# Sum cubic and base on VectorE before the closing reduction: three PSUM slots in place of four in three of four RK4 stages

## The chip, the cores and the metric

The kernel runs on one core of a Trainium2 chip. The metric is the time of one execution on the device in microseconds (us). A core has five engines that run their own instruction streams in order and meet through semaphores: TensorE (PE; its weight loads are listed apart as PEld), VectorE (DVE), ScalarE (ACT), GpSimd (POOL) and SyncE (SP, which here only issues DMAs).

## What is computed

256 time steps of a coupled oscillator network are integrated with a fourth-order Runge-Kutta scheme (four stages a step, each with a 512 x 512 coupling product of a tanh), and each step's state goes through a feed-forward block (FFN). The reference, cut to that:

```python
def _derivative(q, p, drive, coupling, bias):
    i_couple = jnp.tanh(q) @ coupling.T
    dq = q - q ** 3 / 3.0 - p + drive + i_couple + bias
    dp = EPSILON * (q + ALPHA - BETA * p)
    return (dq, dp)

def _rk4_step(q, p, drive, coupling, bias):
    dq1, dp1 = _derivative(q, p, drive, coupling, bias)
    dq2, dp2 = _derivative(q + 0.5 * DT * dq1, p + 0.5 * DT * dp1, drive, coupling, bias)
    dq3, dp3 = _derivative(q + 0.5 * DT * dq2, p + 0.5 * DT * dp2, drive, coupling, bias)
    dq4, dp4 = _derivative(q + DT * dq3, p + DT * dp3, drive, coupling, bias)
    q_next = q + DT / 6.0 * (dq1 + 2 * dq2 + 2 * dq3 + dq4)
    p_next = p + DT / 6.0 * (dp1 + 2 * dp2 + 2 * dp3 + dp4)
    ...
# for each of the 256 steps; then, for the 8 x 256 states q:
x = fwht(x * SU_ug) / SCALE
x_up = x @ W_up.T * (Wscale_ug[:INTER] * SCALE)
x_gate = x @ W_gate.T * (Wscale_ug[INTER:] * SCALE)
x = jax.nn.silu(x_gate) * x_up
x = fwht(x * SU_dp) / SCALE
x = x @ W_down.T * (Wscale_dp * SCALE)
```

The state has 8 batches x 512 units; the FFN widens 512 to 2048 and comes back to 512.

## The kernel before

**Layout.** A state of 8 x 512 lies as a tile of 128 partitions x 32 columns (4 blocks of units x 8 batches). `r[:, i, :]` is the scaled state that enters stage i, i = 0 to 3. Its two column halves, x = 0 and x = 1, are handled apart.

**One stage of the recurrence.** ACT makes for each half a tanh in half precision (`t_parts`, L367, signal `thi_ready`) and one in full precision (`t_full`, L370, `tfull_ready`). DVE takes the rounding error of the first from their difference (`t_low`, L674, `tlo_ready`). PE multiplies with the coupling matrix, split into `c_hi` and `c_lo`: 16 matmuls with `c_lo` that need only the half-precision tanh, then 16 with `c_hi` (function `couple`, L470) that need the rounding errors too: the first four of them those of half 0, the next four those of half 1. After 8 of the 16 the outputs of half 0 are complete (`prod_ready[i][0]`), after 16 those of half 1. The products lie in two PSUM slots for each half. Two more slots, in the PSUM bank between, belong to both halves: `f_slot`, into which DVE writes the cubic term (`cubic`, L705: from the square that ACT makes, L377, times the state), and `base_slot`, into which DVE writes the linear rest (`base`, L725). Two reductions on DVE (`next_r`, L744), one for each half, add the four slots and so make the state of the next stage.

**The rest of the recurrence.** The linear parts that later stages need are made ahead: ACT scales them (`p_terms` L382, `r0_terms` L386, `r1_terms` L393, `p_from` L395 and L398), POOL adds them (L865 for stage 1's base, L871 for stage 2's, L876 for stage 3's, L880 to L888 for the second state variable p). `base` of stage 1, 2 and 3 waits for POOL's sum (`rest_ready`, `r0rest_ready`, `r1rest_ready`).

**The FFN beside it.** From step 19 on PE does, after each stage's 32 coupling matmuls, a fixed share of the FFN of 16 earlier steps: 5, 5, 9 and 5 matmuls of 128 columns in stages 0 to 3 (`gate_up`, L530), one of 512 columns in stages 0, 1 and 3 (`down`, L549), and in some stages Hadamard matmuls (`rotate`, L507): out of each 64 stages 16 have two of them and 8 have four. DVE and ACT have an FFN instruction in most stages (`hidden` L771 in stage 1, `hid_lo` L780 in stage 3).

**The order.** It is written out by hand: all 256 steps are unrolled, and each engine's stream is the order in which its functions are called. In a stage DVE does `t_low` of half 0, `base`, `t_low` of half 1, `cubic`, its FFN work, and the two reductions; stage 0 begins with a `clip` (L687). The reductions' operands:

```python
terms = [rec[:, o:o + 1024].rearrange("p (s c) -> p c s", s=4)[:, x * HW:(x + 1) * HW, :]
         for x, o in enumerate((0, 512))]
f_slot, base_slot = rec[:, 512:512 + SW], rec[:, 768:768 + SW]
```

Of the kernel before, what the change touches and what calls it, by code (L numbers as in the profile page):

```python
# [24 lines left out]
P = 128  # L25
# [97 lines left out]
def build(nc, x_state, x_rows, cond, coupling, w_up, w_gate, w_down, vectors, ws_down, hadamard,  # L123
          identity, out):
    with ExitStack() as ctx:
# [53 lines left out]
        q_sq = sb("q_sq", [P, 4, SW])  # L179
        p = sb("p", [P, SW])  # L180
# [29 lines left out]
        f_slot, base_slot = rec[:, 512:512 + SW], rec[:, 768:768 + SW]  # L210

        def half(ap, x):
            return ap[:, x * HW:(x + 1) * HW]
# [32 lines left out]
        def sem_set(name, *shape):  # L246
# [9 lines left out]
        sq_ready, fq_ready, base_ready = [  # L256
            sem_set(n, 4) for n in ("sq_ready", "fq_ready", "base_ready")]
# [80 lines left out]
        def _(act):  # L338
# [24 lines left out]
            def stage(s, now, at):  # L363
# [218 lines left out]
        def _(dve):  # L582
# [115 lines left out]
            def stage(s, now, at, u_at, first):  # L698
# [3 lines left out]
                def cubic():  # L702

                    dve.wait_ge(sq_ready[i], now)
                    dve.scalar_tensor_tensor(out=f_slot, in0=q_sq[:, i, :], scalar=CUBIC[i], in1=src,  # L705
# [3 lines left out]
                def base():  # L709

                    if i:
                        dve.wait_ge(r_ready[i][1], now)
# [12 lines left out]
                    dve.scalar_tensor_tensor(out=base_slot, in0=in0, scalar=scale, in1=in1,  # L725
                                             op0=ALU.mult, op1=ALU.add).then_inc(base_ready[i], 1)
# [10 lines left out]
            def next_r(s, now):  # L737
                i = s % 4
                for x in range(2):
                    dve.wait_ge(prod_ready[i][x], now)  # L740
                    if x == 0:
# [94 lines left out]
        def _(pool):  # L836
# [102 lines left out]
```

## Time and profile before

| | |
|---|---|
| median of three runs | 1592.71 us (1592.21 to 1593.55) |
| the profiled execution | 1592.55 us, its span 1590.8 us |
| PE busy | 1445.5 us (91%) |
| DVE busy | 1299.7 us (82%) |
| ACT busy | 1196.6 us (75%) |
| POOL busy | 504.3 us (32%) |

The span has three parts: 133.9 us of set-up (loading and splitting weights), 1024 stages of the recurrence up to 1546 us, of which the first 22 steps or so run without the FFN beside them, and a tail of some 45 us in which the FFN of the last steps is finished. In the middle part PE is shown busy nearly all the time, but matmuls are pipelined and the ends of their records are modelled, so that this alone doesn't say that PE is the limit.

### The profile page before, as it was taken

The numbers are of one execution on the slowest core, as the hardware profiler recorded it, in microseconds if no ns is written. First come the engines' busy times: TensorE is split into PE (matmuls) and PEld (weight loads), VectorE is DVE, ScalarE is ACT, GpSimd is POOL, SyncE is SP. The second block draws the span as 40 slices with busy tenths as digits, with TensorE's granted clock in tenths as the row PEclk, the third lists the DMA queues.
The fourth block names the chain that finished last, engine by engine and source line by source line (L and its number), as shares of the span: only waits on it lengthen the run. The fifth ranks groups of instructions, "written<-read, shape, count | busy, mean of one in ns | idle before, by whom it ended". The sixth has DMA issues, their size and how long they took to land.

```text
span 1590.8 us, 103543 instructions
## 1 busy us (share of the span) xinstructions
PE 1445.5 (91%) x40744; PEld 1288.6 (81%) x40744; DVE 1299.7 (82%) x7436; ACT 1196.6 (75%) x8762; POOL 504.3 (32%) x1545
## 2 busy tenths in 40 slices
PE   0035779999999999999999999999999999999999
PEld 0014668899899998989998999989999999989897
DVE  5988778888888888888888888888888888888873
ACT  2305778888888888888888888888888888888873
POOL 0552333333333333333333333333333333333320
PEclk9995559999999999999999999999999999999999
DMA  8200000000000000000000000000000000000000
GB/s 347 112 0 3 4 4 5 4 5 18 5 18 5 5 18 5 18 5 18 5 18 5 18 5 5 18 5 18 5 18 5 18 5 11 11 5 18 5 18 21
DMA packets 9469, 33.01 MB, mean 21 GB/s; under 512 B 914, under 2 KB 1170, under 8 KB 7827
## 3 DMA queue, kind: packets, MB, share of 16 engines
q1 hardware_dynamic: 8978, 26.40, 4.5%
q8 instruction: 318, 5.21, 1.3%
q14 instruction: 173, 1.41, 0.3%
HBM read 22.20 MB, written 4.19 MB: 17 GB/s over the span
## 4 chain that ended last, share of the span: by engine, by line
PE 86%; DVE 10%; ACT 2%; issue 1%; DMA 1%; SPq 0%; DVEq 0%; ACTq 0%
PE rec L470 52%; PE ps_gate L530 11%; PE ps_up L530 10%; PE ps_y L549 10%; PE ps_had L507 2%; DVE r L744 2%; ACT t_parts L367 1%; DVE peak L602 1%; DMA h<-in_hadamard 1%; DVE wd_buf L635 1%; DVE raw L635 1%; DVE t_parts L674 1%; PE ps_up L457 1%; DVE raw L634 1%; DVE wd_buf L634 1%
## 5 line engine op out<-in xcount | busy, mean ns | idle before, releaser
L367 ACT ACTIVATE t_parts<-r 128x16 f16<-128x16 f32 x2048 | 425.4, 208 | 318.0 <-DVE r L744 227.6
L470 PEld LDWEIGHTS rec<-t_parts,c_lo 128*128 128x128 f16 x16384 | 500.6, 96 | 173.2 <-ACT t_parts L367 127.5
L470 PE MATMUL rec<-t_parts,c_lo 128*128 128x32 f16 x16384 | 585.4, 178 | 39.0 <-ACT t_parts L367 37.5
L470 PE MATMUL rec<-t_parts,c_hi 128*128 128x32 f16 x16384 | 582.3, 178 | 1.5 <-DVE t_parts L674 0.2
L470 PEld LDWEIGHTS rec<-t_parts,c_hi 128*128 128x128 f16 x16384 | 497.1, 96 | 3.3 <-DVE t_parts L674 2.9
L744 DVE TENSOR_REDUCE r<-rec 128x16 f32<-128x64 f32 x2048 | 433.5, 224 | 80.2 <-PE rec L470 34.8
L674 DVE TENSOR_TENSOR t_parts<-t_full,t_parts 128x16 f16<-128x16 f32 x2048 | 359.5, 176 | 148.0 <-ACT t_full L370 144.8
L370 ACT ACTIVATE t_full<-r 128x16 f32<-128x16 f32 x2048 | 408.9, 200 | 0.0
L865 POOL TENSOR_TENSOR p_terms<-p_terms,track 128x96 f32<-128x96 f32 x256 | 98.9, 386 | 303.3 <-ACT p_terms L382 303.3
L549 PE MATMUL ps_y<-wd_buf,hid_hi 128*128 128x512 f16 x512 | 193.7, 379 | 0.2 <-ACT hid_hi L407 0.2
L871 POOL TENSOR_TENSOR r_rest<-p_terms,r_terms 128x96 f32<-128x96 f32 x256 | 99.3, 388 | 228.2 <-ACT r_terms L386 221.7
L377 ACT ACTIVATE q_sq<-r 128x32 f32<-128x32 f32 x768 | 163.9, 213 | 0.0
L705 DVE SCALAR_TENSOR_TENSOR rec<-q_sq,r 128x32 f32<-128x32 f32 x768 | 153.7, 200 | 0.9
L876 POOL TENSOR_TENSOR r_rest<-r_rest,r_terms 128x64 f32<-128x64 f32 x256 | 81.3, 318 | 225.9 <-ACT r_terms L393 220.1
L382 ACT ACTIVATE p_terms<-p 128x32 f32<-128x32 f32 x1024 | 146.1, 213 | 0.0
L530 PE MATMUL ps_gate<-xh_hi,wg_lo 128*128 128x128 f16 x1024 | 140.4, 218 | 0.0
L530 PE MATMUL ps_gate<-xh_lo,wg_hi 128*128 128x128 f16 x1024 | 140.3, 218 | 0.0
L530 PE MATMUL ps_up<-xh_hi,wu_lo 128*128 128x128 f16 x1024 | 137.3, 218 | 0.0
L386 ACT ACTIVATE r_terms<-r_clip 128x32 f32<-128x32 f32 x768 | 115.6, 213 | 0.0
L885 POOL TENSOR_TENSOR p_raw<-p_acc,p_from 128x32 f32<-128x32 f32 x256 | 64.5, 252 | 145.3 <-DVE rec L705 145.3
L725 DVE SCALAR_TENSOR_TENSOR rec<-r,r_rest 128x32 f32<-128x32 f32 x512 | 99.0, 193 | 0.5 <-issue 0.5
L530 PE MATMUL ps_up<-xh_hi,wu_hi 128*128 128x128 f16 x1024 | 98.7, 219 | 0.0
(89 smaller groups left out, 2228.9 us busy)
## 6 DMA issues: line engine op xcount, KB each, us to landing
track<-in_w_up SPq DMA_DIRECT2D x1, 4096.0 KB, 15.2
wd_buf<-in_w_gate SPq DMA_DIRECT2D x1, 4096.0 KB, 23.3
raw<-in_w_down SPq DMA_DIRECT2D x1, 4096.0 KB, 27.6
track<-in_x_state SPq DMA_DIRECT2D x1, 4096.0 KB, 12.1
x_res<-in_x_rows SPq DMA_DIRECT2D x16, 256.0 KB, 3.4
out_rows<-y_sb SPq DMA_DIRECT2D x16, 256.0 KB, 2.1
raw<-in_coupling SPq DMA_DIRECT2D x1, 1024.0 KB, 5.6
h<-in_hadamard SPq DMA_DIRECT2D x1, 64.0 KB, 14.8
```

Of the source, the lines that this page charges most:

```text
L367: act.activation(t_parts[:, i % 2, 2 * x:2 * x + 2, 0, :], half(r[:, i, :], x).rearrange("p (k b) -> p k b", b=B), ACT.Tanh, scale=AQ[i] / ...
L370: act.activation(half(t_full[:, :], x), half(r[:, i, :], x), ACT.Tanh, scale=AQ[i] / S).then_inc(tfull_ready[i][x], 1)
L377: act.activation(q_sq[:, i, :], src, ACT.Square, scale=(AQ[i] / 3) ** 0.5 * AQ[i] / S).then_inc(sq_ready[i], 1)
L382: act.activation(p_terms[:, f, :], p[:, :], ACT.Copy, scale=factor).then_inc(pterms_ready, 1)
L386: act.activation(r0_terms[:, f, :], r_clip[:, :], ACT.Copy, scale=factor).then_inc(r0terms_ready, 1)
L470: done = pe.matmul(wide[h][:, 0:copies, 0:moving, o:o + B], w[:, kt, a * P:(a + 1) * P], src.broadcast_to((P, copies, moving, B)), start=( ...
L530: last = pe.matmul(bank[:, 0:ROWS], w[:, kt * INTER + i * P:kt * INTER + (i + 1) * P], (xh_hi, xh_lo)[b][:, c % 2, kt, :], start=(m % 12 = ...
L549: last = pe.matmul(ps_y[c % 2][:, :], (hid_hi, hid_hi, hid_lo)[x][:, :], (wd_hi, wd_lo, wd_hi)[x][:, i * N:(i + 1) * N], start=(i == 0 and ...
L674: dve.tensor_tensor(t_parts[:, i % 2, 2 * x:2 * x + 2, 1, :], half(t_full[:, :], x).rearrange("p (k b) -> p k b", b=B), t_parts[:, i % 2, ...
L705: dve.scalar_tensor_tensor(out=f_slot, in0=q_sq[:, i, :], scalar=CUBIC[i], in1=src, op0=ALU.subtract, op1=ALU.mult, reverse0=True).then_in ...
L744: dve.tensor_reduce(half(r[:, (i + 1) % 4, :], x), terms[x], AX.X, ALU.add).then_inc(r_ready[(i + 1) % 4][x], 1)
L871: pool.tensor_tensor(r0_rest[:, :, :], p_terms[:, 1:4, :], r0_terms[:, :, :], ALU.add).then_inc(r0rest_ready, 1)
```

## The change

In stages 1, 2 and 3:

- the square moves from ACT (L377) to DVE, as the first DVE instruction of the stage; ACT keeps the square of stage 0;
- `base` comes second, ahead of `t_low` of half 0, and writes into a new SBUF tile `base_sb` in place of PSUM;
- `cubic` comes between the two `t_low` and writes into a new SBUF tile `cubic_sb`;
- a new DVE instruction, `joint`, adds the two after the second `t_low` and writes the sum into PSUM, once for each half, next to that half's two product slots;
- the reductions read three slots (48 elements for each partition) in place of four (64), and wait for `joint_ready` in place of `fq_ready` and `base_ready`;
- POOL's first wait in the stage is for `joint_ready` in place of `fq_ready`.

Stage 0 is as before: `f_slot`, `base_slot` and four slots.

```diff
+        terms3 = [rec[:, o:o + 768].rearrange("p (s c) -> p c s", s=3)[:, x * HW:(x + 1) * HW, :]
+                  for x, o in enumerate((0, 768))]
+        joint_slots = rec[:, 512:512 + 2 * (256 + HW)].rearrange("p (x c) -> p x c", x=2)[:, :, 0:HW]
...
                 src = r[:, i, :]
                 if i == 0:
                     act.wait_ge(rclip_ready, now)
-                    src = r_clip[:, :]
-                act.activation(q_sq[:, i, :], src, ACT.Square,
-                               scale=(AQ[i] / 3) ** 0.5 * AQ[i] / S).then_inc(sq_ready[i], 1)
-                if i == 0:
+                    act.activation(q_sq[:, i, :], r_clip[:, :], ACT.Square,
+                                   scale=(AQ[i] / 3) ** 0.5 * AQ[i] / S).then_inc(sq_ready[i], 1)
...
+                def square():
+
+                    dve.wait_ge(r_ready[i][1], now)
+                    dve.scalar_tensor_tensor(out=q_sq[:, i, :], in0=src,
+                                             scalar=AQ[i] * (AQ[i] / S) ** 2 / 3, in1=src,
+                                             op0=ALU.mult, op1=ALU.mult).then_inc(sq_ready[i], 1)
...
+                def joint():
+
+                    dve.wait_ge(fq_ready[i], now)
+                    dve.wait_ge(base_ready[i], now)
+                    dve.tensor_tensor(joint_slots, cubic_sb[:, :].rearrange("p (x c) -> p x c", x=2),
+                                      base_sb[:, :].rearrange("p (x c) -> p x c", x=2),
+                                      ALU.add).then_inc(joint_ready[i], 1)
 
                 if i == 0:
                     clip(now, first)
-                t_low(i, 0, now)
-                base()
-                t_low(i, 1, now)
-                cubic()
+                    t_low(i, 0, now)
+                    base(base_slot)
+                    t_low(i, 1, now)
+                    cubic(f_slot)
+                else:
+                    square()
+                    base(base_sb[:, :])
+                    t_low(i, 0, now)
+                    cubic(cubic_sb[:, :])
+                    t_low(i, 1, now)
+                    joint()
...
-                dve.tensor_reduce(half(r[:, (i + 1) % 4, :], x), terms[x], AX.X,
-                                  ALU.add).then_inc(r_ready[(i + 1) % 4][x], 1)
+                    elif x == 0:
+                        dve.wait_ge(joint_ready[i], now)
+                    dve.tensor_reduce(half(r[:, (i + 1) % 4, :], x), (terms3 if i else terms)[x],
+                                      AX.X, ALU.add).then_inc(r_ready[(i + 1) % 4][x], 1)
...
-                pool.wait_ge(fq_ready[i], now)
+                pool.wait_ge(joint_ready[i] if i else fq_ready[i], now)
```

What stands in a row on DVE in a stage 1 of the middle part, from the end of the reductions of stage 0 to the reductions of stage 1 (`tfull_ready_1_0` is stage 1, half 0). Before:

```order
L674 TENSOR_TENSOR t_parts<-t_full,t_parts 128x2x8 [waits tfull_ready_1_0]
L725 SCALAR_TENSOR_TENSOR rec<-r_clip,p_terms 128x32 [waits rest_ready,r_ready_1_1]
L674 TENSOR_TENSOR t_parts<-t_full,t_parts 128x2x8 [waits tfull_ready_1_1]
L705 SCALAR_TENSOR_TENSOR rec<-q_sq,r 128x32 [waits sq_ready_1]
L771 SCALAR_TENSOR_TENSOR hid<-ps_up,uscale,sil 128x128
L744 TENSOR_REDUCE r<-rec 128x16 [waits base_ready_1,fq_ready_1,prod_ready_1_0]
L744 TENSOR_REDUCE r<-rec 128x16 [waits prod_ready_1_1]
```

Two `t_low` stand first and third. The same place in the changed kernel:

```order
L710 SCALAR_TENSOR_TENSOR q_sq<-r 128x32 [waits r_ready_1_1]
L735 SCALAR_TENSOR_TENSOR base_sb<-r_clip,p_terms 128x32 [waits rest_ready]
L679 TENSOR_TENSOR t_parts<-t_full,t_parts 128x2x8 [waits tfull_ready_1_0]
L717 SCALAR_TENSOR_TENSOR cubic_sb<-q_sq,r 128x32 [waits sq_ready_1]
L679 TENSOR_TENSOR t_parts<-t_full,t_parts 128x2x8 [waits tfull_ready_1_1]
L742 TENSOR_TENSOR rec<-cubic_sb,base_sb 128x2x16 [waits base_ready_1,fq_ready_1]
L798 SCALAR_TENSOR_TENSOR hid<-ps_up,uscale,sil 128x128
L771 TENSOR_REDUCE r<-rec 128x16 [waits joint_ready_1,prod_ready_1_0]
L771 TENSOR_REDUCE r<-rec 128x16 [waits prod_ready_1_1]
```

The first `t_low` (L679) has moved from the first place to the third, behind the square and the base, which waits for POOL's `rest_ready`; the second has moved from the third place to the fifth, behind the cubic. Stages 2 and 3 are moved in the same way, with `r0rest_ready` and `r1rest_ready` in the base.

POOL, from the sum for stage 1 to the p of the next step, before:

```order
L865 TENSOR_TENSOR p_terms<-p_terms,track 128x96 [waits pterms_ready,fq_ready_0]
L871 TENSOR_TENSOR r_rest<-p_terms,r_terms 128x96 [waits r0terms_ready,rest_ready,fq_ready_1]
L876 TENSOR_TENSOR r_rest<-r_rest,r_terms 128x64 [waits r1terms_ready,r0rest_ready,fq_ready_2]
L880 TENSOR_TENSOR p_acc<-r_rest,p_from 128x32 [waits r1rest_ready,pfrom2_ready]
L885 TENSOR_TENSOR p_raw<-p_acc,p_from 128x32 [waits pacc_ready,pfrom3_ready,fq_ready_3]
```

and in the changed kernel:

```order
L892 TENSOR_TENSOR p_terms<-p_terms,track 128x96 [waits pterms_ready,fq_ready_0]
L898 TENSOR_TENSOR r_rest<-p_terms,r_terms 128x96 [waits r0terms_ready,rest_ready,joint_ready_1]
L903 TENSOR_TENSOR r_rest<-r_rest,r_terms 128x64 [waits r1terms_ready,r0rest_ready,joint_ready_2]
L907 TENSOR_TENSOR p_acc<-r_rest,p_from 128x32 [waits r1rest_ready,pfrom2_ready]
L912 TENSOR_TENSOR p_raw<-p_acc,p_from 128x32 [waits pacc_ready,pfrom3_ready,joint_ready_3]
```

The order on POOL is the same; three waits for a cubic have become waits for a joint. The sum that stage 1's base needs (L865, now L892) is released by ACT's `p_terms` and by stage 0's cubic, as before.

## Rows read from the trace of the kernel before

**Rows 1.** Chain that ended last, whole span, share by engine (the page).

```profile
PE 86%; DVE 10%; ACT 2%; issue 1%; DMA 1%; SPq 0%; DVEq 0%; ACTq 0%
```

**Rows 2.** Busy us (instructions) of each engine by stretch, then TensorE's granted clock.

```profile
133.90:240.00 106.10, 80.36 (x2469) 71.41 (x2466) 81.72 (x507) 81.83 (x610) 33.86 (x113) 0.54 0.01 4
...
320.00:1546.00 1226.00, 1224.11 (x35449) 1107.52 (x35447) 1024.89 (x6397) 1009.44 (x7610) 403.21 (x1337) 1.00 0.04 11
```

**Rows 3.** Timeline of DVE, one step: start us, duration us, line, out<-in, [idle before].

```profile
876.60 0.43 DVE L744 TENSOR_REDUCE r<-rec 128x16 f32<-128x64 f32 x2
877.21 0.17 DVE L674 TENSOR_TENSOR t_parts<-t_full,t_parts 128x16 f16<-128x16 f32 x1 [0.18 <-ACT t_full L370]
877.31 0.19 DVE L725 SCALAR_TENSOR_TENSOR rec<-r_clip,p_terms 128x32 f32<-128x32 f32 x1
877.42 0.17 DVE L674 TENSOR_TENSOR t_parts<-t_full,t_parts 128x16 f16<-128x16 f32 x1
877.54 0.20 DVE L705 SCALAR_TENSOR_TENSOR rec<-q_sq,r 128x32 f32<-128x32 f32 x1
877.65 0.35 DVE L771 SCALAR_TENSOR_TENSOR hid<-ps_up,uscale,sil 128x128 f32<-128x128 f32 x1
877.96 0.43 DVE L744 TENSOR_REDUCE r<-rec 128x16 f32<-128x64 f32 x2
...
880.26 0.20 DVE L705 SCALAR_TENSOR_TENSOR rec<-q_sq,r 128x32 f32<-128x32 f32 x1
...
880.68 0.43 DVE L744 TENSOR_REDUCE r<-rec 128x16 f32<-128x64 f32 x2
881.14 0.18 DVE L687 TENSOR_SCALAR r_clip<-r 128x32 f32<-128x32 f32 x1
```

**Rows 4.** Timeline of ACT in the same stage 1.

```profile
876.86 0.21 ACT L367 ACTIVATE t_parts<-r 128x16 f16<-128x16 f32 x1 [0.23 <-DVE r L744]
...
877.19 0.20 ACT L370 ACTIVATE t_full<-r 128x16 f32<-128x16 f32 x1
877.30 0.21 ACT L377 ACTIVATE q_sq<-r 128x32 f32<-128x32 f32 x1
```

**Rows 5.** Timeline of PE's weight loads at the start of the next coupling product.

```profile
877.13 0.48 PEld L470 LDWEIGHTS rec<-t_parts,c_lo 128*128 128x128 f16 x16 [0.19 <-ACT t_parts L367]
```

**Rows 6.** Timeline of POOL in the same stage 1 and the same step's stage 3.

```profile
876.78 0.39 POOL L865 TENSOR_TENSOR p_terms<-p_terms,track 128x96 f32<-128x96 f32 x1 [1.05 <-ACT p_terms L382]
...
880.54 0.25 POOL L885 TENSOR_TENSOR p_raw<-p_acc,p_from 128x32 f32<-128x32 f32 x1 [0.55 <-DVE rec L705]
```

**Rows 7.** Timeline of DVE in a stage 1 in which POOL's sum came late.

```profile
337.81 0.43 DVE L744 TENSOR_REDUCE r<-rec 128x16 f32<-128x64 f32 x2 [0.21 <-PE rec L470]
338.42 0.28 DVE L674 TENSOR_TENSOR t_parts<-t_full,t_parts 128x16 f16<-128x16 f32 x1 [0.19 <-ACT t_full L370]
338.77 0.20 DVE L725 SCALAR_TENSOR_TENSOR rec<-r_clip,p_terms 128x32 f32<-128x32 f32 x1
338.88 0.17 DVE L674 TENSOR_TENSOR t_parts<-t_full,t_parts 128x16 f16<-128x16 f32 x1
338.97 0.19 DVE L705 SCALAR_TENSOR_TENSOR rec<-q_sq,r 128x32 f32<-128x32 f32 x1
339.07 0.34 DVE L771 SCALAR_TENSOR_TENSOR hid<-ps_up,uscale,sil 128x128 f32<-128x128 f32 x1
339.41 0.42 DVE L744 TENSOR_REDUCE r<-rec 128x16 f32<-128x64 f32 x2
```

**Rows 8.** Timeline of POOL in that same late stage 1.

```profile
338.28 0.38 POOL L865 TENSOR_TENSOR p_terms<-p_terms,track 128x96 f32<-128x96 f32 x1 [1.34 <-ACT p_terms L382]
```

**Rows 9.** Reductions by shape on DVE: count | busy us, mean ns | idle before.

```profile
L744 DVE TENSOR_REDUCE r<-rec 128x16 f32<-128x64 f32 x2048 | 433.5, 224 | 80.2 <-PE rec L470 34.8
...
L602 DVE TENSOR_REDUCE peak<-track 128x1 f32<-128x8192 f32 x1 | 8.7, 8680 | 0.0
```

**Rows 10.** Timeline of DVE: reductions of two stages with four Hadamard matmuls each.

```profile
760.48 0.43 DVE L744 TENSOR_REDUCE r<-rec 128x16 f32<-128x64 f32 x2 [0.27 <-PE rec L470]
...
761.90 0.43 DVE L744 TENSOR_REDUCE r<-rec 128x16 f32<-128x64 f32 x2
```

More of the change, by code:

```diff
@@ L179, in build @@
         q_sq = sb("q_sq", [P, 4, SW])
+        cubic_sb = sb("cubic_sb", [P, SW])
+        base_sb = sb("base_sb", [P, SW])
         p = sb("p", [P, SW])
@@ L254, in build @@
                                        "prod_ready")]
-        sq_ready, fq_ready, base_ready = [
-            sem_set(n, 4) for n in ("sq_ready", "fq_ready", "base_ready")]
+        sq_ready, fq_ready, base_ready, joint_ready = [
+            sem_set(n, 4) for n in ("sq_ready", "fq_ready", "base_ready", "joint_ready")]
         rclip_ready, p_ready, qhi_ready, qlo_ready = [
@@ L700, in stage, with cubic, base @@
                 src = r_clip[:, :] if i == 0 else r[:, i, :]
-                def cubic():
+                def square():
[3 more added lines that the diff above has]
+                                             op0=ALU.mult, op1=ALU.mult).then_inc(sq_ready[i], 1)
+                def cubic(out):
                     dve.wait_ge(sq_ready[i], now)
-                    dve.scalar_tensor_tensor(out=f_slot, in0=q_sq[:, i, :], scalar=CUBIC[i], in1=src,
+                    dve.scalar_tensor_tensor(out=out, in0=q_sq[:, i, :], scalar=CUBIC[i], in1=src,
                                              op0=ALU.subtract, op1=ALU.mult,
                                              reverse0=True).then_inc(fq_ready[i], 1)
-                def base():
-                    if i:
-                        dve.wait_ge(r_ready[i][1], now)
+                def base(out):
                     if i == 0:
@@ L724, in base @@
                         in0, scale, in1 = r[:, 2, :], R2_TO_3, r1_rest[:, 0, :]
-                    dve.scalar_tensor_tensor(out=base_slot, in0=in0, scalar=scale, in1=in1,
+                    dve.scalar_tensor_tensor(out=out, in0=in0, scalar=scale, in1=in1,
                                              op0=ALU.mult, op1=ALU.add).then_inc(base_ready[i], 1)
+                def joint():
[4 more added lines that the diff above has]
+                                      ALU.add).then_inc(joint_ready[i], 1)
                 if i == 0:
                     clip(now, first)
-                t_low(i, 0, now)
-                base()
-                t_low(i, 1, now)
-                cubic()
+                    t_low(i, 0, now)
[9 more added lines that the diff above has]
+                    joint()
                 if i == 2:
@@ L740, in next_r @@
                     dve.wait_ge(prod_ready[i][x], now)
-                    if x == 0:
+                    if x == 0 and i == 0:
                         dve.wait_ge(fq_ready[i], now)
                         dve.wait_ge(base_ready[i], now)
-                    dve.tensor_reduce(half(r[:, (i + 1) % 4, :], x), terms[x], AX.X,
-                                      ALU.add).then_inc(r_ready[(i + 1) % 4][x], 1)
+                    elif x == 0:
+                        dve.wait_ge(joint_ready[i], now)
+                    dve.tensor_reduce(half(r[:, (i + 1) % 4, :], x), (terms3 if i else terms)[x],
+                                      AX.X, ALU.add).then_inc(r_ready[(i + 1) % 4][x], 1)
             def down_low(n, x):
```

## The prediction

> **What bounds the kernel now.** The page's chain of waits comes first. It puts 86% of the span on PE [rows 1], and the busy time by stretch shows PE busy for 1224 of the 1226 us of the middle part, at the full granted clock [rows 2]. Read alone, this says that TensorE is the limit and that no edit on VectorE matters. But ends of matmuls are modelled, so I looked at who waits inside one stage, in the timelines of the engines. I count from the start of a pair of reductions, at 876.60 [rows 3]. ACT starts the tanh of half 0 at 0.26 and the full-precision tanh of half 1 at 0.59 (it ends at 0.79) [rows 4]. DVE starts the first `t_low` at 0.61, the base at 0.71, the second `t_low` at 0.82, the cubic at 0.94, `hidden` at 1.05, and the next reductions at 1.36 [rows 3]. The next `c_lo` weights are loaded at 0.53, 0.06 after ACT's first tanh has ended at 0.47, and their wait is put down to that tanh [rows 4, 5].
>
> So a stage is a ring: reductions, tanh, `t_low`, matmuls, reductions. PE fills its wait with FFN matmuls almost exactly, which is why it looks full. Whether the second `t_low` lies on that ring shows where POOL's sum for stage 1 is late. There the base doesn't start at 0.71 but at 0.96, just after POOL's end, the second `t_low` starts at 1.07 in place of 0.82, and the next reductions at 1.60 in place of 1.36 [rows 7, 8]. A delay of 0.25 at `t_low` became 0.24 at the reductions. There are eight such stages in the trace, one every 176 us or so; one stands here. So the second `t_low` has practically no slack, and what makes it late is paid in full.
>
> **What the change removes.** Each reduction of stages 1 to 3 reads 48 elements for each partition in place of 64. One over 64 takes 224 ns, one over 8192 takes 8680 ns [rows 9]; that is (8680 - 224) / 8128 = 1.04 ns an element, so 16 elements are 17 ns. Of a pair, the first one's 17 ns lie on the ring (the second begins when PE's last matmuls are done). Bounds: 0, if the fixed part rules, and some 0.03. I take 0.02 a stage, three stages a step.
>
> ACT loses three squares of 0.21 a step [rows 4]. They stand behind the four tanh and nobody on the ring but the cubic waits for them; ACT idles 0.23 before the next tanh [rows 4]. I cost this gain at nothing, since the cover (idle time) is there already.
>
> **What it adds: places in DVE's queue.** VectorE works in order. Ahead of the second `t_low` there now stand the square, the base, the first `t_low` and the cubic, where there were the first `t_low` and the base. What one instruction costs the next is the distance of their starts when nothing is waited for. The late stage shows it: base to `t_low` 0.11, `t_low` to cubic 0.09, cubic to `hidden` 0.10 [rows 7]; in the ordinary stage cubic to `hidden` is 0.11 [rows 3]. The square and the joint aren't in this trace; the nearest rows are these, and for the square's start the clip of stage 0, which waits for the same reduction and starts 0.46 after the pair [rows 3].
>
> *Stages 2 and 3.* The reductions before them end 0.02 earlier, so: square 0.44, base 0.55, first `t_low` 0.66, cubic 0.75, second `t_low` 0.85 to 0.86, against 0.82 now. The pause of 0.18 before the first `t_low` [rows 3] takes one and a half of the four places, not all of them. The first `t_low` is later too (0.66 for 0.61), but PE wants it only after 16 matmuls, so it still comes in time. I take +0.03 for each of the two stages; bounds -0.02 (the places cost nothing) and +0.06.
>
> *Stage 1.* The base waits for POOL's sum, and everything behind it on DVE waits with it, both `t_low` among them. POOL's sum runs from 0.18 to 0.57 [rows 6], and it is released by ACT's `p_terms` of stage 0, which the change leaves alone. In the late stage the base starts 0.10 to 0.11 after the sum's end (338.66 to 338.77) [rows 7, 8], so now at about 0.67. Until now this wait is hidden, because the base stands behind the first `t_low` and starts only at 0.71. Then: first `t_low` 0.78, cubic 0.87, second `t_low` 0.97, against 0.82. That is +0.15; bounds +0.05 (no wait for POOL, the queue alone) and +0.18.
>
> *The joint* waits for the cubic's end: in stage 1 the cubic at 0.87 takes 0.20, with 0.03 for the signal (as from the pair's end at 881.11 to the clip at 881.14 [rows 3]) the joint starts at 1.10 and ends, at the 0.19 of a base, at 1.29, ahead of the reductions at 1.51. `hidden` follows it at 1.21 and the reductions want DVE 0.30 later (0.31 now [rows 3]), which just fits. In stages 2 and 3 it ends near 1.20, ahead of 1.39. POOL's next sums now wait for the joint in place of the cubic: some 0.03 to 0.15 later, while their readers come a whole stage later; POOL's p follows the cubic by 0.08 (880.46 to 880.54 [rows 3, 6] for the cubic of stage 3, which is of the same form) and has time until stage 0's base. I cost these waits at nothing; if that cover is gone it would be a few hundredths a step.
>
> **A rule against the change.** In these rows DVE instructions of 0.17 to 0.20 start 0.09 to 0.11 apart [rows 7]. The Trainium skill, page "VectorE: DVE Perf Modes", section "The DRAIN you can't avoid", says that the next instruction doesn't start until the pipe is empty, while its section "Two Vector instructions with no wait between them" lets one that isn't held start earlier. By the first, places would cost whole durations, the second `t_low` would start near 1.20 in all three stages, some 0.38 late, and the sum would be an estimated 3 x 0.38 x 236 = 270 us; the trace agrees with the second.
>
> **The sum.** A step of ordinary stages: +0.15 + 0.03 + 0.03 - 0.02 (stage 0 only gains) = +0.19. Of 16 steps, 10 are such. In 4 steps PE has two Hadamard matmuls more in each stage and is about full at 1.36; I take the same, since the delays lie on the ring and not on PE. In 2 steps it has four more, and a stage takes 1.42 (760.48 to 761.90 [rows 10]): there 0.06 is hidden, POOL's sum comes 0.06 earlier within stage 1, and I take +0.04 for the step. Mean: (14 x 0.19 + 2 x 0.04) / 16 = 0.17. The first 20 steps or so run without the FFN at a granted clock of about half (mean 0.54 up to 240 us; the lower level, 1.2 GHz) [rows 2], where PE's matmuls are slower and hide part of it: I take half, 2 us. The other 236 steps give 0.17 x 236 = 40 us. Against the profiled execution, 1592.55 us (span 1590.8 and 1.75 around it, and as good as the median, 1592.71): 1592.5 + 42 = **1634 us**.
>
> **The rivals.** *POOL isn't waited for* (the sum starts earlier or its signal is quicker than the late stage shows): then stage 1 has the queue alone, base 0.57, second `t_low` 0.87, +0.05, a step +0.09, and 14/16 x 0.09 x 236 + 1 = 20 us: 1612. For it: the late stage is an unusual one. Against: all eight show the same distance. Chance 0.09.
>
> *Faster: the queue has room.* If the four places cost 0.36 in all (0.80, where the second `t_low` stands once the reduction is 0.02 shorter, less 0.44) and the base of stage 1 doesn't wait, nothing is late and the reductions' gain stays: 0.02 a stage (17 ns), three stages, in the ordinary steps alone, 0.05 x 236 x 10/16, and 1 in the first steps: 8 us, 1584. For it: the idle 0.18 before `t_low`. Against: the places sum to 0.42. Chance 0.06.
>
> *PE is the bound after all* and hides both signs: 1592. Against it: the late stages. Chance 0.03.
>
> *Worse: DVE and POOL get in each other's way.* In the late stage the first `t_low`, which ran beside POOL's sum, took 0.28 for 0.17 and ended 0.03 after POOL [rows 7, 8]. The square of stage 1 now runs beside that sum, but would be done by 0.65, before the base may start. If one more instruction on the ring in each step is held by 0.11, in stage 3 say, beside POOL's p, that is 0.11 x 236 x 14/16 = 23 us more: 1657. Chance 0.05. That the reductions get no shorter would add 12 us and lies inside the range.
>
> **How the numbers follow.** The forecast has a chance of 0.77, its own range is 1620 to 1648. With the first rival the range is 1608 to 1652. A measurement of this kernel tells about 0.2% (3 us) from no change: faster 0.06, same 0.04, slower 0.90.
>
> **What would show it.** In the changed kernel: reductions of about 207 ns in three stages; in stage 1 the base 0.10 after POOL's end with DVE idle before it; the second `t_low` at about 0.97 in stage 1 and 0.85 in stages 2 and 3; weights of `c_hi` waiting for DVE's `t_low`; stages of 1.51, 1.39, 1.39 and 1.34; PE with visible idle time. It would be wrong if the starts on DVE were closer than 0.09, or if the second `t_low` stayed at 0.80.

## The result and the profile after

The changed kernel takes 1603.02 us (median of four runs, 1601.80 to 1603.29) against 1592.46 us for the kernel before; the ratio is 1.0064, with a 95% interval of 1.0047 to 1.0081. It is slower, as forecast, but by 10.6 us in place of 42, and the time lies below the range of 1620 to 1648. The profiled execution took 1603.29 us, with a span of 1601.5.

First the middle part, busy us of PE, PEld, DVE, ACT and POOL (instructions), then the granted clock, answering to the last of [rows 2]:

```profile
320.00:1557.00 1237.00, 1235.27 (x35455) 1126.88 (x35454) 1139.13 (x7735) 929.63 (x6940) 405.69 (x1337) 1.00 0.04 11
```

DVE has 114 us more to do than before and ACT 80 less, over a stretch that is 11 us longer. PE is shown as full as ever. Next the reductions by shape (count | busy us, mean ns | idle before), answering to [rows 9]:

```profile
L771 DVE TENSOR_REDUCE r<-rec 128x16 f32<-128x48 f32 x1536 | 313.3, 207 | 49.3 <-PE rec L475 15.3 <-issue 0.4
...
L771 DVE TENSOR_REDUCE r<-rec 128x16 f32<-128x64 f32 x512 | 106.8, 223 | 29.2 <-PE rec L475 17.9
```

With three slots they take 207 ns for 223: the gain of 16 ns is there at the size forecast (17). What eats it is seen in the timeline of DVE over one step without Hadamard matmuls (start us, duration us, line, out<-in), answering to [rows 3]:

```profile
881.52 0.42 DVE L771 TENSOR_REDUCE r<-rec 128x16 f32<-128x64 f32 x2
881.98 0.19 DVE L710 SCALAR_TENSOR_TENSOR q_sq<-r 128x32 f32<-128x32 f32 x1
882.12 0.19 DVE L735 SCALAR_TENSOR_TENSOR base_sb<-r_clip,p_terms 128x32 f32<-128x32 f32 x1
882.23 0.17 DVE L679 TENSOR_TENSOR t_parts<-t_full,t_parts 128x16 f16<-128x16 f32 x1
882.32 0.19 DVE L717 SCALAR_TENSOR_TENSOR cubic_sb<-q_sq,r 128x32 f32<-128x32 f32 x1
882.42 0.17 DVE L679 TENSOR_TENSOR t_parts<-t_full,t_parts 128x16 f16<-128x16 f32 x1
882.54 0.20 DVE L742 TENSOR_TENSOR rec<-cubic_sb,base_sb 128x32 f32<-128x32 f32 x1
882.64 0.35 DVE L798 SCALAR_TENSOR_TENSOR hid<-ps_up,uscale,sil 128x128 f32<-128x128 f32 x1
882.95 0.41 DVE L771 TENSOR_REDUCE r<-rec 128x16 f32<-128x48 f32 x2
883.39 0.19 DVE L710 SCALAR_TENSOR_TENSOR q_sq<-r 128x32 f32<-128x32 f32 x1
...
883.79 0.17 DVE L679 TENSOR_TENSOR t_parts<-t_full,t_parts 128x16 f16<-128x16 f32 x1
...
884.31 0.41 DVE L771 TENSOR_REDUCE r<-rec 128x16 f32<-128x48 f32 x2
...
885.68 0.41 DVE L771 TENSOR_REDUCE r<-rec 128x16 f32<-128x48 f32 x2
...
887.02 0.23 DVE L771 TENSOR_REDUCE r<-rec 128x16 f32<-128x64 f32 x1
```

and POOL's sum for stage 1 in the same step:

```profile
881.70 0.39 POOL L892 TENSOR_TENSOR p_terms<-p_terms,track 128x96 f32<-128x96 f32 x1 [1.02 <-ACT p_terms L387]
```

From one pair of reductions to the next, stages 1, 2, 3 and 0 take 1.43, 1.36, 1.37 and 1.34 (rows are rounded to 0.01), in place of about 1.36 each: 1.36 for stage 1 and 2.72 for stages 2 and 3 together [rows 3], and about the same for stage 0. So stage 1 lost 0.06 to 0.07, stages 2 and 3 about 0.01 each, and stage 0 gained 0.02: 0.06 to 0.07 a step. In stage 1 the second `t_low` starts 0.90 after the pair and ends at 1.07 (before: 0.82 and 0.99); in stage 2 it starts at 0.84 and ends at 1.01 (before: 0.82 and 1.00). The medians over all stages from 320 us on without Hadamard matmuls leave less to rounding: stages 1, 2, 3 and 0 take 1.421, 1.368, 1.368 and 1.341 in place of 1.358 or 1.359, and the second `t_low` of stage 1 ends at 1.062 in place of 0.998. What each stage lost is what the end of its second `t_low` lost: from there to the next reductions the median is 0.359 in each of the four stages, and 0.360 before. The ring and its critical place are therefore as the prediction had them. How late `t_low` would be was wrong: the base of stage 1 starts 0.60 after the pair, 0.03 after POOL's end (882.09), not 0.10.

### The profile page after: what moved, and what is told of

The parts are those of the page before. It is cut to its first block, busy times and chain, and to the rows that moved or that the text cites. A ratio compares the mean times of both kernels' runs of the same rounds, so it can differ in the third digit from the quotient of the medians.

```text
span 1601.5 us, 104311 instructions
## 1 busy us (share of the span) xinstructions
PE 1458.4 (91%) x40744; PEld 1310.8 (82%) x40744; DVE 1430.6 (89%) x8972; ACT 1105.2 (69%) x7994; POOL 507.1 (32%) x1545
## 4 chain that ended last, share of the span: by engine, by line
PE 87%; DVE 9%; ACT 2%; DMA 1%; issue 1%; POOL 0%; SPq 0%; DVEq 0%; POOLq 0%; ACTq 0%
PE rec L475 52%; PE ps_gate L535 11%; PE ps_up L535 11%; PE ps_y L554 10%; PE ps_had L512 2%; DVE r L771 2%; ACT t_parts L374 1%; DVE peak L607 1%; DMA h<-in_hadamard 1%; DVE wd_buf L640 1%; DVE raw L640 1%; PE ps_gate L462 1%; DVE raw L639 1%; DVE wd_buf L639 1%; DVE wu_lo L624 1%
## 5 line engine op out<-in xcount | busy, mean ns | idle before, releaser
L475 PE MATMUL rec<-t_parts,c_hi 128*128 128x32 f16 x16384 | 600.3, 178 | 1.2 <-DVE t_parts L679 1.1
L475 PEld LDWEIGHTS rec<-t_parts,c_hi 128*128 128x128 f16 x16384 | 515.4, 96 | 3.6 <-DVE t_parts L679 2.0
L771 DVE TENSOR_REDUCE r<-rec 128x16 f32<-128x48 f32 (+1 forms) x2048 | 420.1, 211 | 78.5 <-PE rec L475 33.2
L377 ACT ACTIVATE t_full<-r 128x16 f32<-128x16 f32 x2048 | 407.8, 199 | 0.0
L679 DVE TENSOR_TENSOR t_parts<-t_full,t_parts 128x16 f16<-128x16 f32 x2048 | 346.4, 169 | 0.6 <-ACT t_full L377 0.2
L892 POOL TENSOR_TENSOR p_terms<-p_terms,track 128x96 f32<-128x96 f32 x256 | 99.7, 389 | 297.5 <-ACT p_terms L387 297.5
L710 DVE SCALAR_TENSOR_TENSOR q_sq<-r 128x32 f32<-128x32 f32 x768 | 147.2, 192 | 26.6
L742 DVE TENSOR_TENSOR rec<-cubic_sb,base_sb 128x32 f32<-128x32 f32 x768 | 153.5, 200 | 0.7 <-issue 0.7
L717 DVE SCALAR_TENSOR_TENSOR cubic_sb<-q_sq,r 128x32 f32<-128x32 f32 x768 | 139.9, 182 | 0.0
```

Of the source, the lines that this page charges most:

```text
L377: act.activation(half(t_full[:, :], x), half(r[:, i, :], x), ACT.Tanh, scale=AQ[i] / S).then_inc(tfull_ready[i][x], 1)
L475: done = pe.matmul(wide[h][:, 0:copies, 0:moving, o:o + B], w[:, kt, a * P:(a + 1) * P], src.broadcast_to((P, copies, moving, B)), start=( ...
L679: dve.tensor_tensor(t_parts[:, i % 2, 2 * x:2 * x + 2, 1, :], half(t_full[:, :], x).rearrange("p (k b) -> p k b", b=B), t_parts[:, i % 2, ...
L710: dve.scalar_tensor_tensor(out=q_sq[:, i, :], in0=src, scalar=AQ[i] * (AQ[i] / S) ** 2 / 3, in1=src, op0=ALU.mult, op1=ALU.mult).then_inc( ...
L717: dve.scalar_tensor_tensor(out=out, in0=q_sq[:, i, :], scalar=CUBIC[i], in1=src, op0=ALU.subtract, op1=ALU.mult, reverse0=True).then_inc(f ...
L742: dve.tensor_tensor(joint_slots, cubic_sb[:, :].rearrange("p (x c) -> p x c", x=2), base_sb[:, :].rearrange("p (x c) -> p x c", x=2), ALU. ...
```

## The experiments

My theory after this result: the time is set by when the second `t_low` ends; it is pushed back by its place in VectorE's queue and, in stage 1, by the base's wait for POOL; and the forecast's 0.10 between POOL's end and the base held for the base of the kernel before, but not for this one. Rivals: the added instructions as such, the joint or POOL's later release cost the time; or the 0.10 came from a `t_low` that was caught beside POOL's sum.

**One part alone: the square.** In the kernel before, VectorE makes the square of stages 1 to 3 first thing in the stage; all else stays.

```diff
                 if i == 0:
                     clip(now, first)
+                else:
+                    square()
                 t_low(i, 0, now)
```

> The kernel before, with one part of the change alone: in stages 1 to 3 the square is made by VectorE as its first instruction and no longer by ScalarE; base, cubic, four slots and the order of the rest stay. Theory (a place ahead of the second t_low costs only what the pause before the first t_low doesn't cover): the square goes at 0.46 into that pause of 0.18, the first t_low stays at 0.61 and the second at 0.82, so 1592.5 us, within 2. Rival (every added VectorE instruction costs its place of 0.10 in each of three stages): 0.3 x 236 x 14/16 = 62 us more, 1654.

Measured: 1592.96 us, ratio 0.9996 (0.9987 to 1.0006). An instruction of 0.19 in each of 768 stages costs nothing; the second `t_low` still ends at 0.999, so it fits into the pause before the first `t_low`. The rival, that every added instruction costs its place, has fallen. So has a gain from ScalarE's relief, which is in this kernel too.

**The cubic behind the second `t_low`.** In the changed kernel:

```diff
                     t_low(i, 0, now)
-                    cubic(cubic_sb[:, :])
                     t_low(i, 1, now)
+                    cubic(cubic_sb[:, :])
                     joint()
```

> The changed kernel with the cubic moved behind the second t_low (square, base, both t_low, cubic, joint). Theory (what the change costs is the cubic's place ahead of the second t_low and the wait of stage 1's base): the second t_low is back at 0.82 in stage 1 and 0.81 in stages 2 and 3; what is late next is the joint (it waits for the cubic's end, so it starts at 1.13) and the FFN instruction behind it. If that instruction holds VectorE for less than 0.11, stages are 1.36, 1.34, 1.34, 1.34 and the time is 1583. If it holds it for most of its duration (hidden 0.35 less 0.08, hid_lo 0.28 less 0.08), stage 1 becomes 1.50 and stage 3 1.43, and the time some 26 us over the changed kernel, 1629. Rival (the joint or the reductions cost the time, not the place of t_low): 1603 as before the swap.

Measured: 1643.66 us, ratio 1.0313 (1.0298 to 1.0329): the second branch, and worse than it. The timeline of DVE, stages 1 and 2 of one step:

```profile
902.11 0.43 DVE L771 TENSOR_REDUCE r<-rec 128x16 f32<-128x64 f32 x2
...
903.35 0.34 DVE L798 SCALAR_TENSOR_TENSOR hid<-ps_up,uscale,sil 128x128 f32<-128x128 f32 x1
903.61 0.31 DVE L771 TENSOR_REDUCE r<-rec 128x16 f32<-128x48 f32 x2
...
904.72 0.20 DVE L742 TENSOR_TENSOR rec<-cubic_sb,base_sb 128x32 f32<-128x32 f32 x1
904.83 0.18 DVE L699 SCALAR_TENSOR_TENSOR track<-r_clip,track 128x32 f16<-128x32 f32 x1
905.02 0.33 DVE L771 TENSOR_REDUCE r<-rec 128x16 f32<-128x48 f32 x2
...
906.45 0.20 DVE L771 TENSOR_REDUCE r<-rec 128x16 f32<-128x48 f32 x1
```

`hidden` holds VectorE for 0.26 (903.35 to 903.61), and stage 1 takes 1.50; stage 3 takes 1.43. Both were expected to 0.01. The second `t_low` of stage 1 is back at 0.82, as expected, but it no longer decides. Stage 2 should have been 1.34 and takes 1.41: there the reductions start 0.10 after the joint's end (904.92). That is the same 0.10 as in the late stage, again at an instruction with two waits; the runs on waits below take up the question at the base. (Another instruction, `track`, stands between the joint and the reductions. It starts 0.19 ahead of them, where such instructions start 0.09 to 0.11 apart when none waits; no run takes it away.) So the changed kernel's order, with the cubic ahead of the second `t_low`, is a compromise: it makes `t_low` a little late in order not to make the joint and what follows it much later.

**POOL's sum cut in two, the part that the base needs first.** In the changed kernel; the base of stage 1 waits for `first_ready` in place of `rest_ready`:

```diff
-                    pool.tensor_tensor(p_terms[:, 0:3, :], p_terms[:, 0:3, :], ...
+                    pool.tensor_tensor(p_terms[:, 0, :], p_terms[:, 0, :], track[:, bass.ds(at, SW)],
+                                       ALU.add).then_inc(first_ready, 1)
+                    pool.tensor_tensor(p_terms[:, 1:3, :], p_terms[:, 1:3, :], ...
```

> The changed kernel with POOL's sum for stage 1 cut in two: the 32 columns that stage 1's base reads come first, with a signal of their own, the other 64 after them. Nothing is moved on VectorE. Theory (in stage 1 the base, and both t_low behind it, wait for POOL until 0.60 where VectorE's queue would let them start at 0.57): stage 1 falls from 1.42 to 1.39, the others stay, 0.03 x 236 x 14/16 = 6 us less, 1597. Rival (stage 1 is late by VectorE's queue or by the instruction hidden, not by POOL): 1603.

Measured: 1614.97 us, ratio 1.0135 (1.0120 to 1.0150): slower than the changed kernel, so neither. DVE and then POOL in a stage 1:

```profile
885.94 0.43 DVE L771 TENSOR_REDUCE r<-rec 128x16 f32<-128x64 f32 x2
886.40 0.29 DVE L710 SCALAR_TENSOR_TENSOR q_sq<-r 128x32 f32<-128x32 f32 x1
886.61 0.18 DVE L735 SCALAR_TENSOR_TENSOR base_sb<-r_clip,p_terms 128x32 f32<-128x32 f32 x1
...
887.42 0.21 DVE L771 TENSOR_REDUCE r<-rec 128x16 f32<-128x48 f32 x1
```

```profile
886.12 0.25 POOL L892 TENSOR_TENSOR p_terms<-p_terms,track 128x32 f32<-128x32 f32 x1 [1.02 <-ACT p_terms L387]
886.32 0.32 POOL L894 TENSOR_TENSOR p_terms<-p_terms,track 128x64 f32<-128x64 f32 x1
```

The base's part was done at 886.37, and yet the base starts at 886.61. The square, which started at 886.40 during POOL's second sum, takes 0.29 in place of 0.19 and ends 0.05 after that sum (886.64 to 886.69), and the base stands behind it. The wait was taken away and a collision put in its place; the run tells nothing on the wait itself.

**POOL's sum late on purpose, in the kernel before and in the changed one.** An idle sum of 64 columns goes ahead of it:

```diff
+                    pool.tensor_tensor(spare[:, :, :], q_cond[:, :].unsqueeze(1).broadcast_to((P, 2, SW)),
+                                       q_cond[:, :].unsqueeze(1).broadcast_to((P, 2, SW)),
+                                       ALU.add)
                     pool.tensor_tensor(p_terms[:, 0:3, :], p_terms[:, 0:3, :], ...
```

> The kernel before with an idle sum of 64 columns on POOL ahead of its sum for stage 1, so that this comes some 0.32 later in every step, as it did in the late stages of its trace. It tells what the 0.10 between POOL's end and the base was made of. If POOL's signal takes 0.10 to VectorE: base 0.10 after POOL's end in every step. If the signal takes 0.03 and the rest came from the first t_low, which was caught beside POOL's sum: base still 0.10 after POOL's end here, with a first t_low of 0.28, but only 0.03 after it where no t_low runs beside the sum (the same delay in the changed kernel, run next). Stage 1 about 1.60, the time some 55 us over the kernel before, about 1648, by either.

> The changed kernel with the same idle sum of 64 columns on POOL ahead of its sum for stage 1 as in x4_late_before. There the base started 0.10 after POOL's end (0.81 to 0.91) and 0.07 after the end of a first t_low that was caught beside POOL; here no t_low stands ahead of the base, and the base waits for one semaphore in place of two. If POOL's signal itself takes 0.10: base at 0.91, stage 1 about 1.74. If it takes 0.03, as in the ordinary stage 1 of the changed kernel (0.567 to 0.600): base at 0.84, the square held by POOL until about 0.86, stage 1 about 1.67, the time about 1660.

Measured, one execution each: 1634.33 us and 1661.91 us. The first is below its 1648: POOL's two sums overlap, so that the second ends at 0.81 rather than 0.89, and stage 1 takes 1.55 rather than 1.60. In the kernel before (DVE, then POOL):

```profile
898.04 0.23 DVE L675 TENSOR_TENSOR t_parts<-t_full,t_parts 128x16 f16<-128x16 f32 x1 [0.19 <-ACT t_full L371]
898.34 0.20 DVE L726 SCALAR_TENSOR_TENSOR rec<-r_clip,p_terms 128x32 f32<-128x32 f32 x1
```

```profile
897.85 0.39 POOL L869 TENSOR_TENSOR p_terms<-p_terms,track 128x96 f32<-128x96 f32 x1
```

and in the changed kernel:

```profile
911.88 0.40 DVE L711 SCALAR_TENSOR_TENSOR q_sq<-r 128x32 f32<-128x32 f32 x1
912.26 0.19 DVE L736 SCALAR_TENSOR_TENSOR base_sb<-r_clip,p_terms 128x32 f32<-128x32 f32 x1
```

```profile
911.84 0.39 POOL L896 TENSOR_TENSOR p_terms<-p_terms,track 128x96 f32<-128x96 f32 x1
```

The base starts 0.10 after POOL's end in the first (898.24 to 898.34) and 0.03 after it in the second (912.23 to 912.26), and so it is in the median over all steps. So POOL's signal takes 0.03, and 0.07 are something else. The changed kernel's own trace has it as well. In seven of its stages 1 after 320 us POOL's sum is late by accident, as in [rows 8], and there the base starts 0.03 after it. One of them (DVE, then POOL):

```profile
871.04 0.19 DVE L735 SCALAR_TENSOR_TENSOR base_sb<-r_clip,p_terms 128x32 f32<-128x32 f32 x1 [0.28 <-POOL p_terms L892]
```

```profile
870.57 0.44 POOL L892 TENSOR_TENSOR p_terms<-p_terms,track 128x96 f32<-128x96 f32 x1 [1.31 <-ACT p_terms L387]
```

The kernel before and the changed one differ at this place in two things: what ran beside the sum (a `t_low` or the square), and the number of the base's waits, two in the kernel before and one in the changed kernel. The next two runs tell them apart.

**Two waits at the base, in either order.** The changed kernel, with the base's wait for the reductions put back (first as in the kernel before, ahead of POOL's, as shown; then the same two lines behind it):

```diff
                 def base(out):
+                    if i:
+                        dve.wait_ge(r_ready[i][1], now)
                     if i == 0:
                         dve.wait_ge(p_ready, now)
```

> The changed kernel with the base's second wait put back (for the reductions of the same stage, long met), so that the base of stages 1 to 3 waits for two semaphores as in the kernel before. Nothing else is moved. Theory (the 0.10 that the forecast read from the late stage was made of 0.03 for POOL's signal and 0.07 for an instruction with two waits whose one that stands apart is met last): base of stage 1 at 0.67 in place of 0.60, stage 1 1.49 in place of 1.42, stages 2 and 3 unchanged, 0.07 x 236 x 15/16 = 15 us more, 1618. Rival (the 0.07 came from the first t_low caught beside POOL's sum): base stays at 0.60, 1603.

> As x6_two_waits, with the base's two waits written in the other order: POOL's signal first, the reductions' signal last. In x6_two_waits the trace has POOL's signal in an instruction of its own (a semaphore event on VectorE that ends at 0.62, the base starts 0.044 later) and the reductions' signal in the base itself. Theory (what costs 0.07 is that the wait that stands apart is met last): now the long-met wait stands apart, the base starts at 0.60 again, stage 1 is 1.42 and the time 1603 to 1606. Rival (an instruction with two waits costs 0.07 whichever is met last): stage 1 1.49, 1625.

Measured: 1625.15 us, ratio 1.0201 (1.0185 to 1.0217), and 1609.96 us, ratio 1.0109 (1.0092 to 1.0126). In the first (DVE, then POOL):

```profile
892.91 0.42 DVE L773 TENSOR_REDUCE r<-rec 128x16 f32<-128x64 f32 x2
...
893.57 0.19 DVE L737 SCALAR_TENSOR_TENSOR base_sb<-r_clip,p_terms 128x32 f32<-128x32 f32 x1
```

```profile
893.09 0.39 POOL L894 TENSOR_TENSOR p_terms<-p_terms,track 128x96 f32<-128x96 f32 x1 [1.02 <-ACT p_terms L387]
```

and in the second:

```profile
885.76 0.43 DVE L773 TENSOR_REDUCE r<-rec 128x16 f32<-128x64 f32 x2
...
886.35 0.19 DVE L737 SCALAR_TENSOR_TENSOR base_sb<-r_clip,p_terms 128x32 f32<-128x32 f32 x1
```

```profile
885.93 0.39 POOL L894 TENSOR_TENSOR p_terms<-p_terms,track 128x96 f32<-128x96 f32 x1 [1.02 <-ACT p_terms L387]
```

With POOL's signal in the wait that stands apart, the base starts 0.66 after the pair and 0.10 after POOL's end (0.09 in these rounded rows); with the long-met signal there, it starts at 0.59 to 0.60, 0.03 after POOL's end (886.32). One wait more in the program, for a signal that has always come already, moves stage 1 from 1.42 to 1.49 when it is written first, and leaves it at 1.42 when it is written last. The `t_low` rival would have left the first of the two at 0.60, and has fallen. The trace shows the waiting instruction apart, as a semaphore event of VectorE's queue (durations in ns, minimum, median and maximum). In the first kernel it has the line of stage 1's wait for POOL's sum:

```profile
L729 DVEq EVENT_SEMAPHORE  x256: 21/21/21, 134.7 to 1575.2; - x128
```

In the second kernel the event has the line of the wait for the reductions. Both kernels are some 7 us over what their stage 1 explains. From 320 us on they have more stages that are over 30 ns longer than the median of their kind (64 and 63, against 37 in the changed kernel and 39 before). That is about 5 us of it: these stages are longer by 12 and 11 us in all, against 7 and 6. Why they are more, with 768 instructions added to VectorE's stream, no run here shows.

**The base ahead of the square.** The base needs nothing of its own stage. So it can stand in VectorE's pause between the reductions and the square, if POOL's sum is there by then. The first kernel moves the base, cuts POOL's sum for stage 1 in two with the first part released by the first of ScalarE's four `p_terms` (the base of stage 1 waits for that part alone, as above), and holds POOL's `p_acc` back until the first `t_low` of stage 3; the second leaves `p_acc` where it was; the third only moves the base.

```diff
                 else:
-                    square()
                     base(base_sb[:, :])
+                    square()
                     t_low(i, 0, now)
...
-                    pool.wait_ge(pterms_ready, 4 * now)
+                    pool.wait_ge(pterms_ready, 4 * now - 3)
+                    pool.tensor_tensor(p_terms[:, 0, :], p_terms[:, 0, :], track[:, bass.ds(at, SW)],
+                                       ALU.add).then_inc(first_ready, 1)
+                    pool.wait_ge(pterms_ready, 4 * now)
...
+                    pool.wait_ge(tlo_ready[3][0], now)
                     pool.wait_ge(pfrom2_ready, now)
```

> The changed kernel with the base ahead of the square in stages 1 to 3 (it needs nothing of its own stage, so it can stand in VectorE's pause between the reductions and the square), POOL's sum for stage 1 cut in two with the first part released by the first of ScalarE's four p_terms, and POOL's p_acc kept back until the first t_low of stage 3, so that it doesn't run beside the base. Theory (the second t_low is what counts): it is back at 0.82 in stage 1 and 0.81 in stages 2 and 3, nothing else becomes late (hidden from 1.02 to the reductions at 1.36 needs 0.26), and the shorter reductions remain: stages 1.36, 1.34, 1.34, 1.34, 0.05 x 236 x 10/16 + 1 = 8 us under the kernel before, 1584. Rival (POOL's longer or moved work holds VectorE's two-input instructions): somewhere between 1590 and 1615.

> As x7_base_first, but POOL's p_acc is left where it was, so that it runs from about 0.31 to 0.56 of stage 3 beside the base at 0.33. If an instruction of VectorE with two inputs in SBUF that starts during a sum on POOL ends no earlier than 0.05 after that sum (as in x3_split, where the square of stage 1 ended at 0.751 and POOL at 0.703): the base of stage 3 ends at 0.61, the square 0.11 later, the cubic at 0.76 and the second t_low at 0.86 in place of 0.81, stage 3 1.39 in place of 1.34 and the time 0.05 x 236 x 14/16 = 10 us over x7_base_first. If POOL's sums don't hold VectorE: the same as x7_base_first.

> The changed kernel with the base ahead of the square in stages 1 to 3, and POOL as in the changed kernel. It tells how much of x7_base_first came from POOL's cut sum. Theory (VectorE works in order, so all that stands behind a waiting base waits with it): in stages 2 and 3 POOL's sums are there in time and the second t_low is back at 0.81, 1.34 each; in stage 1 the base waits for POOL until 0.60 with the square behind it (0.70), first t_low 0.80, cubic 0.92 (it waits for the square), second t_low 1.02, stage 1 1.54. A step +0.18 - 0.05 = +0.13 against the kernel before, 0.13 x 236 x 14/16 = 27 us, 1619. Rival (the base's place ahead of the square alone made the gain): 1582.

Measured: 1581.41 us, ratio 0.9926 (0.9913 to 0.9938); 1581.36 us, ratio 0.9926 (0.9912 to 0.9939); and 1629.40 us, ratio 1.0233 (1.0217 to 1.0248). The first two beat the kernel before by 11 us. DVE in a stage 1 of the first:

```profile
870.29 0.43 DVE L771 TENSOR_REDUCE r<-rec 128x16 f32<-128x64 f32 x2
870.63 0.18 DVE L735 SCALAR_TENSOR_TENSOR base_sb<-r_clip,p_terms 128x32 f32<-128x32 f32 x1
870.75 0.19 DVE L710 SCALAR_TENSOR_TENSOR q_sq<-r 128x32 f32<-128x32 f32 x1
...
871.11 0.17 DVE L679 TENSOR_TENSOR t_parts<-t_full,t_parts 128x16 f16<-128x16 f32 x1
...
871.64 0.41 DVE L771 TENSOR_REDUCE r<-rec 128x16 f32<-128x48 f32 x2
...
872.99 0.21 DVE L771 TENSOR_REDUCE r<-rec 128x16 f32<-128x48 f32 x1
```

POOL's first part ends ahead of the base now (870.41). Base and square fill the pause, the second `t_low` is back at 0.82, and the shorter reductions remain as a gain: stage 1 takes 1.35 to 1.36, stage 2 1.35. The same place in the third kernel:

```profile
893.70 0.43 DVE L771 TENSOR_REDUCE r<-rec 128x16 f32<-128x64 f32 x2
894.29 0.19 DVE L735 SCALAR_TENSOR_TENSOR base_sb<-r_clip,p_terms 128x32 f32<-128x32 f32 x1 [0.17 <-POOL p_terms L892]
894.40 0.18 DVE L710 SCALAR_TENSOR_TENSOR q_sq<-r 128x32 f32<-128x32 f32 x1
...
895.25 0.41 DVE L771 TENSOR_REDUCE r<-rec 128x16 f32<-128x48 f32 x2
```

It shows what stands behind a waiting instruction: the base waits for POOL until 0.59 and the square waits behind it, and the stage takes 1.55 here (median 1.56), 0.12 to 0.14 more than the changed kernel's; stage 2, at 1.34, is even shorter, and stage 3, at 1.37 to 1.38, at most 0.01 longer, so it is stage 1 that makes this kernel the slowest of the three. POOL's earlier part is thus what the gain rests on.

The second kernel did as well as the first, against what I expected of it: `p_acc` and the base start at the same 0.01 us there, and it is POOL that takes longer (0.29 for 0.25), with the base at its 0.18. In the third kernel `p_acc` mostly starts 0.02 or more ahead of the base, and then the base pays. The second kernel, DVE then POOL, and the third, DVE then POOL:

```profile
873.30 0.18 DVE L735 SCALAR_TENSOR_TENSOR base_sb<-r,r_rest 128x32 f32<-128x32 f32 x1
```

```profile
873.30 0.29 POOL L910 TENSOR_TENSOR p_acc<-r_rest,p_from 128x32 f32<-128x32 f32 x1
```

```profile
896.92 0.28 DVE L735 SCALAR_TENSOR_TENSOR base_sb<-r,r_rest 128x32 f32<-128x32 f32 x1
```

```profile
896.90 0.25 POOL L907 TENSOR_TENSOR p_acc<-r_rest,p_from 128x32 f32<-128x32 f32 x1
```

## Why the prediction was right in its direction and wrong in its size

**Right: the bound.** The second `t_low` has no slack. In stages without Hadamard matmuls the next reductions start 0.358 to 0.361 after its end (medians by kernel and stage), in eleven of the twelve kernels here, while the stages take from 1.34 to 1.67. The exception is the kernel with the cubic behind the second `t_low`, with 0.44 to 0.51 in stages 1 to 3: there the joint, or the FFN instruction behind it, comes later. PE's 86% of the chain [rows 1] hid this bound, and the late stages showed it.

**Right: the reductions.** 17 ns each were forecast and 16 measured (223 to 207), and they came through on the ring: stage 0, which has no change but the shorter pair ahead of it, went from 1.36 to 1.34.

**Right: the square is free, and the joint, `hidden` and POOL's later release cost nothing.** The joint's end and `hidden` fit, as worked out; the swap of the cubic showed what they cost when they don't.

**Wrong: the term of stage 1.** The step that failed is "In the late stage the base starts 0.10 to 0.11 after the sum's end ..., so now at about 0.67". The distance was read rightly from the late stage [rows 7, 8], and it is 0.10 in each of its kind. But it belonged to the base of the kernel before, with two waits; the change takes one of them away (`r_ready_1_1`, which the base's line has before the change and no longer has after it), and I gave that no price. Of the forecast's +0.15 for stage 1, 0.07 were this: the base starts 0.03 after POOL's end, at 0.60. The run that puts the wait back has the base at 0.66 and stage 1 at 1.49, close to the forecast's 0.67 and 1.51. That it takes 1625 us, inside the range, is in part luck: without the 7 us that its stage 1 doesn't explain it would be 1618, below the range. The rival "POOL isn't waited for" was therefore nearer, though its 1612 is too long as well. It was not as it was told either: the base does wait for POOL, until 0.60 where its queue alone would let it start at 0.57, with a signal that is quicker.

**Wrong by a little: the places.** Four were put at 0.42 and measure 0.40 (883.39 to 883.79). And a `t_low` that doesn't wait takes 0.17 from start to end, where one that waits for its tanh takes 0.01 more (mean of all 169 ns for 176). In stages 2 and 3 the second `t_low` ends 0.01 late in place of 0.03; the same 0.02 lie in stage 1. This is read from the rows; no run tries it apart. Together the wait and the places turn the forecast's 0.19 a step into 0.06 to 0.07.

**Wrong by a little: the other steps.** The 4 steps of 16 with two Hadamard matmuls were to lose as much as an ordinary one; they lose 0.05 (median) for its 0.06. The 2 with four were put at +0.04 and lose nothing, and the first 20, put at 2 us, lose some 0.3 us in the traces. (The FFN's matmuls start in step 19, at 242 us; the "22 steps or so" given for the time before the change is too many.) With the measured step, the forecast's own sum runs so: 10 ordinary steps of 16 at +0.065, 4 at about +0.05 and 2 at 0 is 0.053 a step and 12.5 us over 236 steps; measured 10.6. Of the 31 us between forecast and result, by the same sum, the wait is some 15, the places some 12, and the other steps some 4.

## What to carry to other kernels

When two engines seem to fill the time, look for a stage in which something came late by accident: if the lateness reaches the end in full, that instruction is on the ring, whatever the shares say. An instruction added on an in-order engine costs nothing while it fits into a pause ahead of the critical one, and what it waits for then counts for all that stands behind it; so work that needs nothing of its own stage goes into the earliest pause, and its producer has to be moved with it. Read a distance between a signal and an instruction together with the number of its waits, and where two are needed, let the one that comes last be the one inside the instruction (for the base here, the one written first).

## What the runs showed of the hardware

**A wait that stands apart costs 0.07 us when it is met last.** The base with one semaphore starts 0.03 after the end of POOL's sum, at 0.60. With two, one stands in a queue instruction of its own; if that one is met last, the base starts 0.10 after POOL's end, at 0.66. The order in which the program writes the two decides which: the one written last stood apart, in both orders tried. The reductions of the swapped kernel, 0.10 after the joint, look like the same thing (their wait for the joint is written last and stands apart in the trace); that was not tried apart.

**VectorE and GpSimd hold each other up, and the first to start wins.** A VectorE instruction with two inputs in SBUF that starts during a sum on POOL ends no earlier than about 0.05 after that sum (0.03 for the 16 columns of a `t_low`): the square in 0.29 and 0.40, the base in 0.28. One that starts ahead of POOL keeps its time, and POOL's sum takes 0.04 more (`p_acc` 0.29 for 0.25; in the changed kernel's late stage above, where the square starts at 870.57 as POOL does, 0.44 for 0.39). By the profile's starts the border lies a little behind POOL's: over all stages 3 of the last two kernels above, the base still keeps its 0.18 where it starts less than 0.016 behind `p_acc`, and takes 0.24 to 0.28 where it starts 0.017 to 0.06 behind it. The Trainium skill, page "SBUF — State Buffer", section "Who interferes with whom", says that a VectorE instruction with two SBUF inputs contends with a GpSimd one that reads SBUF and that issue order decides who blocks; the traces agree, with these numbers. The same numbers fit the square of stage 1, which starts during POOL's sum in the changed kernel and pays nothing: its own end at 0.65 is later than 0.05 after POOL's end at 0.57.
